# Four-layer adjacency network: the stage between the third and the fourth layer written as a pipeline over eight groups of row tiles

## The chip, the core and the metric

The kernel runs on one core of one Trainium2 chip. The metric is device time in microseconds for one execution. The version before takes 11429.62 us, the median of three runs (11420.22 to 11430.43 us). The execution that was profiled took 11455.58 us, of which the span from the first to the last instruction is 11453.8 us.

## What is computed

There are 8192 nodes with 128 features and a sparse symmetric adjacency matrix. Four layers follow one another, each `x = layernorm(x + layer(x, adj))`. Layer 0 is a graph attention with four heads, layer 1 a maximum over neighbours, layer 2 an attention with scores from x itself, layer 3 an attention on projected features. The part that the change touches is the end of layer 2 and the beginning of layer 3:

```python
x = _layernorm(x + _L2_gnn_ref(adj, x, L2_gnn_attn))   # alpha @ emb, alpha a row-wise softmax
# layer 3
h = input @ W
a_src = a[:OUT, 0]
a_dst = a[OUT:, 0]
e = leaky_relu((h @ a_src)[:, None] + (h @ a_dst)[None, :])
valid = (adj > 0) & (h.sum(axis=1) != 0)[None, :]
...
def _layernorm(x, eps=1e-5):
    return (x - mean(x)) / sqrt(var(x) + eps)
```

So this stage divides the attention's sums by their total, adds x, normalises each row of 128, multiplies by the 128 x 128 matrix W, and takes three numbers from each row of h: its product with a_src, its product with a_dst, and its plain sum.

## The kernel before

The program is a row of phases. Each phase opens its own buffers and semaphores, gives each engine a list of instructions, and ends with a barrier of all engines; nothing of the next phase starts before the last transfer of this one has landed. The phases are `operands0`, `read_and_sum0`, `finish0`, `parts1`, `maxima1`, `finish1`, `attend` (third layer, called t2), `finish2`, `attend` (fourth layer, t3) and `finish3`. The order inside a phase is the order in which the code is written; semaphores alone tie the engines together. `finish2` is the phase that changes. Its neighbours stay as they are.

The 8192 rows stand as 64 row tiles of 128: buffer `X[P, T, P]` holds row p of tile t in partition p, with T = 64. A name with the prefix `p_` in the trace is a buffer of a phase; `p_h_...` is one of `finish2`.

In `finish2` before (lines 1244 to 1306):

- SyncE issues five loads in a row (lines 1260 to 1264): U (the sums of the attention and their total, 4128 KB, in pieces of 516 bytes), the identity, X (4096 KB), W and the two halves of `a` spread over all partitions. All five count on one semaphore, `loaded`, and VectorE and TensorE wait for all of them.
- VectorE then works on all 64 tiles at once. Each instruction of it covers 128 x 8192 elements: the product with the reciprocal of the total (1291), the sum with X (1293), then `normalise` (542 to 550) with the sum of each row, the difference from the mean, the square, the sum of squares, and the product with the reciprocal root. ScalarE takes only the root (554).
- When all of X is ready, SyncE stores it to `x_3`, and `project` begins: TensorE transposes two tiles (136), ScalarE copies each out of PSUM (149), TensorE multiplies it with W (141), VectorE copies the result to h (155). This goes on in pairs, 32 times.
- VectorE multiplies all of h with each half of `a` (1298), sums the products by row (1299), and sums h itself (1301). A few small instructions (1302 to 1305) mask the scores of rows whose sum is zero.
- SyncE stores the scores as columns (1269), then all of h to `h_3` (1270), then the scores as a row: TensorE transposes them (874), ScalarE copies them (879) and SyncE stores them to `rows` (884). The phase ends when all have landed, and `attend` t3 begins with line 1023.

## Time and profile before

| figure | value |
| --- | --- |
| device time, median of three | 11429.62 us |
| device time of the profiled execution | 11455.58 us |
| its span | 11453.8 us |
| TensorE matmul busy | 9458.8 us (83% of the span) |
| VectorE busy | 9619.2 us (84%) |
| ScalarE busy | 5038.3 us (44%) |
| mean granted TensorE clock | 0.935 of full speed |

The shares are averages over ten phases, which have different limits, so they say little about one of them. `finish2` occupies the stretch from 9228.45 us (its first instruction) to 9416.27 us (the first instruction of the next phase), 187.82 us or 1.6% of the span. The readings are therefore of the timeline of this stretch, and of places elsewhere in the program where instructions of the new kinds already occur.

### The profile page before, as it was taken

Reading aid. Unit: us, or ns where it says so; the run is one execution under the profiler, and the core shown is the slowest. Engines: PE = TensorE matmul, PEld = TensorE weight load, DVE = VectorE, ACT = ScalarE, POOL = GpSimd, SP = SyncE. Lnnn points to the kernel's source line nnn. Section 1 sums busy time; section 2 is a strip of 40 time slices with the busy share of each in tenths; the row PEclk is TensorE's granted clock in tenths of the full one; section 3 lists DMA queues with packets and bytes.
Section 4 is the critical chain, followed back from the end, with each engine's and each line's share of the span. In section 5 each row is a group of like instructions: output and inputs, shape, how many; then the busy total and the mean of one; then the engine's idle time right before and its main releaser. Section 6 shows DMA issues by size and latency. Waiting matters only on the chain. (4 is left out here: it accounts for less than half of the span.)

```text
span 11453.8 us, 303826 instructions
## 1 busy us (share of the span) xinstructions
PE 9458.8 (83%) x112534; PEld 7072.6 (62%) x112904; DVE 9619.2 (84%) x10885; ACT 5038.3 (44%) x4193; POOL 3.2 (0%) x6
## 2 busy tenths in 40 slices
PE   1588888888908999999999999956999937888884
PEld 0588888888903444444444444426999927888883
DVE  3577777777968888888888888878999959999996
ACT  3555555554201111111111111107999928888883
POOL 0000000000000000000000000000000000000000
PEclk6899999999959999999999999978999969999997
DMA  6999999999432111111111111113333327777774
GB/s 214 320 288 283 284 286 286 286 284 262 107 124 63 33 32 34 34 33 33 33 34 33 34 34 33 34 56 133 101 100 100 101 101 147 152 153 153 152 153 116
DMA packets 1984010, 1498.81 MB, mean 131 GB/s; under 512 B 1675042, under 2 KB 1808674, under 8 KB 1948452
## 3 DMA queue, kind: packets, MB, share of 16 engines
q1 hardware_dynamic: 1956644, 1467.15, 50.5%
q10 hardware_dynamic: 26752, 23.54, 0.7%
q8 instruction: 378, 6.19, 0.2%
q14 instruction: 236, 1.93, 0.1%
HBM read 747.97 MB, written 338.69 MB: 95 GB/s over the span
## 5 line engine op out<-in xcount | busy, mean ns | idle before, releaser
L755 PE MATMUL p_rowv<-p_hot,p_parts 128*128 x16568 | 3789.5, 380 | 151.1 <-issue 72.9
L755 PEld LDWEIGHTS p_rowv<-p_hot,p_parts 128*128 128x128 bf16 x16920 | 1602.4, 98 | 2277.1 <-issue 494.2
L829 DVE TENSOR_TENSOR p_best<-p_rowv,p_best x2050 | 2509.2, 1224 | 313.3 <-PE p_rowv L755 238.2
L435 DVE SCALAR_TENSOR_TENSOR p_s_m<-p_s_negs,p_s_d,p_s_mask 128x1024 bf16<-128x1024 f32 x1536 | 1881.6, 1281 | 756.6 <-DMA p_s_mask<-maskn 642.8
L807 ACT CAST p_order<-p_count 128x512 bf16<-128x512 f32 x1032 | 579.6, 588 | 3684.9 <-PE p_count L746 3533.5
L471 PE MATMUL p_s_acc<-p_s_rhs,p_s_m 128*128 128x66 bf16 x49152 | 2164.4, 193 | 22.1 <-issue 22.1
L1208 PE MATMUL p_acc<-p_vals,p_wT 128*128 128x128 f32 x16384 | 2040.0, 279 | 0.0
L1208 PEld LDWEIGHTS p_acc<-p_vals,p_wT 128*128 128x128 f32 x16384 | 1950.4, 195 | 0.7
L471 PEld LDWEIGHTS p_s_acc<-p_s_rhs,p_s_m 128*128 128x128 bf16 x49152 | 1892.1, 97 | 24.2 <-issue 24.2
L820 DVE TENSOR_SCALAR p_hot<-p_order,p_turn 128x1024 bf16 x2820 | 1316.4, 481 | 215.6 <-issue 185.6
L466 PE MATMUL p_s_acc<-p_s_rhs,p_s_mask 128*128 128x132 bf16 x12288 | 1413.8, 223 | 0.0
L462 PE MATMUL p_s_acc<-p_s_rhs,p_s_mask 128*128 128x64 bf16 x4096 | 789.2, 193 | 530.8 <-DVE p_s_m L440 526.6
L1193 PE MATMUL p_pT<-p_ident,p_v 128*128 128x128 f32 x8192 | 1103.2, 279 | 136.7 <-DVE p_v L1100 72.6
L1085 DVE CUSTOM_DVE_ANT_0 p_v<-p_dall,p_neg 128x2048 f32<-128x2048 f32 x512 | 1171.2, 2288 | 21.4 <-DMA p_neg<-negn 21.1
L1094 DVE SCALAR_TENSOR_TENSOR p_v<-p_v,p_low 128x2048 f32<-128x2048 f32 x512 | 1171.1, 2287 | 13.4 <-ACT p_v L1150 13.4
L484 ACT ACTIVATE p_s_side<-p_s_negs,p_s_steep 128x1024 bf16<-128x1024 f32 x512 | 588.9, 1150 | 1308.5 <-PE p_s_acc L471 1303.5
L1147 ACT ACTIVATE p_low<-p_v,p_off 128x2048 f32<-128x2048 f32 x512 | 1028.5, 2009 | 80.7 <-DVE p_off L1069 68.3
L1150 ACT ACTIVATE p_v<-p_v,p_off 128x2048 f32<-128x2048 f32 x512 | 1027.7, 2007 | 16.7
L1157 ACT COPY p_wT<-p_pT 128x1024 f32<-128x1024 f32 x896 | 886.6, 1007 | 284.2 <-PE p_acc L1208 249.5
L1193 PEld LDWEIGHTS p_pT<-p_ident,p_v 128*128 128x128 f32 x8192 | 917.3, 143 | 148.0 <-issue 146.1
L466 PEld LDWEIGHTS p_s_acc<-p_s_rhs,p_s_mask 128*128 128x128 bf16 x12288 | 767.0, 97 | 3.1 <-issue 3.1
L462 PEld LDWEIGHTS p_s_acc<-p_s_rhs,p_s_mask 128*128 128x128 bf16 x4096 | 401.6, 98 | 555.8 <-DVE p_s_m L440 550.8
(203 smaller groups left out, 4155.4 us busy)
## 6 DMA issues: line engine op xcount, KB each, us to landing
p_s_raw<-in_adj SPq DMA_DIRECT2D x256, 1024.0 KB, 6.6
p_neg<-negn SPq DMA_DIRECT2D x512, 512.0 KB, 4.1
maskn<-p_s_one SPq DMA_DIRECT2D x256, 512.0 KB, 8.5
negn<-p_s_neg SPq DMA_DIRECT2D x256, 512.0 KB, 9.4
p_s_rhs<-rhs SPq DMA_DIRECT2D x512, 214.0 KB, 3.5
p_s_negs<-rows SPq DMA_DIRECT2D x8, 2048.0 KB, 16.4
rhs<-p_o_r SPq DMA_DIRECT2D x4, 3168.0 KB, 10.4
sums<-p_s_st ACTq DMA_DIRECT2D x8, 1584.0 KB, 16.8
```

The costliest lines, as they stand in the source:

```text
L435: nc.vector.scalar_tensor_tensor(m1[:, k % 2, hd], negs[:, ch % 2, hd], hd_cols[:, bass.ds(i * STEPS + k, 1), hd:hd + 1].rearrange("p a c ...
L462: nc.tensor.matmul(acc[:, t, U0W:U0W + T], mask[:, k, tile], rhs[:, k, RW:], start=False, stop=False, skip_group_check=True)
L466: nc.tensor.matmul(acc[:, t, W2:U0W].rearrange("p (h c) -> p h c", c=HW), mask[:, k, tile], both[:, :, 1], start=False, stop=False, skip_g ...
L471: last = nc.tensor.matmul(acc[:, t, hd * 2 * HW:(hd + 1) * 2 * HW], m1[:, k % 2, hd, tile], rhs[:, k, lo:lo + 2 * HW], start=False, stop=F ...
L755: last = nc.tensor.matmul(rowv[:, bass.ds(s % ROWS, 1), h].rearrange("p a c -> p (a c)"), parts[:, part, pair * 2 + side], hot[:, side, ba ...
L820: return nc.vector.tensor_scalar(hot[:, side, bass.ds(s % RING, 1)].rearrange("p a c -> p (a c)"), order[:, k, side], turn[:, bass.ds(rank ...
L829: nc.vector.tensor_tensor(cols_, rowv[:, bass.ds((s + ROWS - LAG) % ROWS, 1)].rearrange("p a h c -> p (a h c)"), cols_, ALU.max).then_inc( ...
L1085: nc.vector.tensor_tensor_reduce(out=v[:, n % VS], in0=dall[:, q * QW:(q + 1) * QW], in1=neg[:, n % NS], scale=1.0, scalar=4 * NEG, op0=AL ...
L1094: nc.vector.scalar_tensor_tensor(v[:, n % VS], v[:, n % VS], 0.0, low[:, n % 2], ALU.max, ALU.max, accum_out=zpart[:, t, q:q + 1]).then_in ...
L1147: nc.scalar.activation(low[:, n % 2], v[:, n % VS], ACT.Exp, bias=off[:, 1, t:t + 1], scale=SLOPE).then_inc(high_ok, 1)
L1193: last = nc.tensor.transpose(pT[:, g % PS, b * P:(b + 1) * P], v[:, n % VS, c:c + P], ident[:])
L1208: last = nc.tensor.matmul(acc[:, t % 2, :P], wT[:, g % WS, b * P:(b + 1) * P], vals[:, j], start=False, stop=j == T - 1, skip_group_check= ...
```

## The change

`finish2` is written anew for eight groups of eight row tiles (G = 8, NGR = 8).

- Loads: W, the identity and `a` come first and `a` comes as two columns instead of being spread over all partitions. U and X follow in eight pieces each, with one semaphore for each group.
- VectorE, for a group (`add`): the reciprocal of eight totals, then for each tile one instruction that multiplies U, adds X and gives the row sums as an accumulated output; then the negated mean. ScalarE squares each tile with the negated mean as bias and accumulates the sums of squares. VectorE (`norm`) makes the variance, ScalarE the root, VectorE the reciprocal, and one instruction for each tile subtracts the mean and scales.
- TensorE transposes a group of eight tiles, ScalarE copies all eight at once, TensorE multiplies each with W, and VectorE (`keep`) copies eight results at once.
- W gets three more columns, W @ a_src, W @ a_dst and W @ 1, which TensorE makes once at the start (by a transpose of W and one product). The three numbers of each row then come out of the product with W as columns 128 to 130, and the five passes over all of h are gone. The fifth small instruction, which wrote `sc[:, 2]`, is gone as well; that column now holds the row sum.
- The stores of `x_3` and `h_3` go out group by group, and the scores behind them.

The written order on VectorE is `add(g)`, `norm(g - 1)`, `keep(g - 2)`; on ScalarE, squares of g, root of g, copy of g - 1; on TensorE, transposes of g, products of g.

```diff
 
 
     def finish2(sb, ps, sem, block):
-        ident = ident_of["h"] = sb("h_ident", [P, P], F32)
-        X, tmp, stat = sb("h_X", [P, T, P], F32), sb("h_tmp", [P, T, P], F32), sb("h_stat", [P, 3, T], F32)
+        G = 8
+        NGR = T // G
+        ident = sb("h_ident", [P, P], F32)
+        X = sb("h_X", [P, T, P], F32)
         U = sb("h_U", [P, T, P + 1], F32)
-        W = sb("h_W", [P, P], F32)
+        junk = sb("h_junk", [P, G, P], F32)
+        W = sb("h_W", [P, P + 3], F32)
+        WT = sb("h_WT", [P, P], F32)
+        at = sb("h_at", [P, 3], F32)
+        xT = sb("h_xT", [P, 2, G, P], F32)
         h = sb("h_h", [P, T, P], F32)
-        at = sb("h_at", [P, 2, P], F32)
+        inv = sb("h_inv", [P, T], F32)
+        stat = sb("h_stat", [P, 5, T], F32)
         sc = sb("h_sc", [P, 5, T], F32)
-        loaded, dch, var_ok, std_ok, x_ok, x_st, sc_ok = (
-            sem("h_" + n) for n in ("loaded", "dch", "var_ok", "std_ok", "x_ok", "x_st", "sc_ok"))
+        pW = ps("h_pW", [P, SUB], F32)
+        pT = ps("h_pT", [P, G, P], F32)
+        pH = ps("h_pH", [P, G, 2 * P], F32)
+        (loaded, at_ok, wt_tr, wt_ok, wa_mm, w_ok, dch, mean_ok, ssq_ok, var_ok, std_ok, x_ok, turned, xT_ok, h_mm, h_ok, x_st,
+         sc_ok) = (sem("h_" + n) for n in (
+             "loaded", "at_ok", "wt_tr", "wt_ok", "wa_mm", "w_ok", "dch", "mean_ok", "ssq_ok", "var_ok", "std_ok", "x_ok", "turned", "xT_ok",
+             "h_mm", "h_ok", "x_st", "sc_ok"))
+        in_g = [sem(f"h_in{g}") for g in range(NGR)]
         rt, ra, rs = write_rows(lambda n: sc[:, 1], ident, sb, ps, sem, "h", 1)
-        tensor, scalar, vector = project(None, sem, ps, sb, "h", lambda t: X[:, t], W, P, h, (loaded, 80), (x_ok, 1))
         blk = block()
+
+        def group(g):
+            return slice(g * G, (g + 1) * G)
 
         @blk.sync
         def _(sp):
-            sp.dma_start(U[:], sums[:, :, :P + 1].rearrange("t p c -> p t c")).then_inc(loaded, 16)
+            sp.dma_start(W[:, :P], W3).then_inc(loaded, 16)
             sp.dma_start(ident[:], c_ident).then_inc(loaded, 16)
-            sp.dma_start(X[:], x_2).then_inc(loaded, 16)
-            sp.dma_start(W[:], W3).then_inc(loaded, 16)
-            sp.dma_start(at[:], a3.rearrange("(k c) a -> a k c", k=2).partition_broadcast(P)
-                         .rearrange("q a k c -> q (a k) c")).then_inc(loaded, 16)
-            sp.wait_ge(x_ok, 1)
-            sp.dma_start(x_3, X[:]).then_inc(x_st, 16)
+            sp.dma_start(at[:, 0:1], a3[:P]).then_inc(loaded, 16)
+            sp.dma_start(at[:, 1:2], a3[P:]).then_inc(loaded, 16)
+            for g in range(NGR):
+                sp.dma_start(U[:, group(g)], sums[group(g), :, :P + 1].rearrange("t p c -> p t c")).then_inc(in_g[g], 16)
+                sp.dma_start(X[:, group(g)], x_2[:, group(g)]).then_inc(in_g[g], 16)
+            for g in range(NGR):
+                sp.wait_ge(x_ok, g + 1)
+                sp.dma_start(x_3[:, group(g)], X[:, group(g)]).then_inc(x_st, 16)
+                sp.wait_ge(h_ok, g + 1)
+                sp.dma_start(h_3[:, group(g)], h[:, group(g)]).then_inc(x_st, 16)
             sp.wait_ge(sc_ok, 1)
             sp.dma_start(cols[:, :4], sc[:, :4]).then_inc(x_st, 16)
-            sp.dma_start(h_3, h[:]).then_inc(x_st, 16)
             rs(sp, 4)
-            sp.wait_ge(x_st, 48)
-
-        @blk.scalar
-        def _(act):
-            root(act, stat, var_ok, std_ok)
-            scalar(act)
-            ra(act)
-
-        @blk.tensor
-        def _(pe):
-            tensor(pe)
-            pe.wait_ge(sc_ok, 1)
-            rt(pe)
+            sp.wait_ge(x_st, 16 * (2 * NGR + 1))
 
         @blk.vector
         def _(dve):
             link = chain(dve, dch)
-            dve.wait_ge(loaded, 80)
-            link(nc.vector.reciprocal(stat[:, 0], U[:, :, P]))
-            link(nc.vector.tensor_tensor(tmp[:], U[:, :, :P], stat[:, 0].unsqueeze(2).broadcast_to([P, T, P]),
-                                         ALU.mult))
-            link(nc.vector.tensor_tensor(X[:], X[:], tmp[:], ALU.add))
-            normalise(dve, link, X, tmp, stat, var_ok, std_ok)
-            dve.sem_inc(x_ok, 1)
-            vector(dve)
-            for k in range(2):
-                link(nc.vector.tensor_tensor(tmp[:], h[:], at[:, k].unsqueeze(1).broadcast_to([P, T, P]), ALU.mult))
-                link(nc.vector.tensor_reduce(sc[:, k], tmp[:], AX.X, ALU.add))
-
-            link(nc.vector.tensor_reduce(stat[:, 0], h[:], AX.X, ALU.add))
-            link(nc.vector.tensor_scalar(sc[:, 3], stat[:, 0], 0.0, None, ALU.not_equal))
+
+            def add(g):
+
+                dve.wait_ge(in_g[g], 32)
+                link(nc.vector.reciprocal(inv[:, group(g)], U[:, group(g), P]))
+                for t in range(g * G, g * G + G):
+                    last = nc.vector.scalar_tensor_tensor(X[:, t], U[:, t, :P], inv[:, t:t + 1], X[:, t], ALU.mult, ALU.add,
+                                                          accum_out=stat[:, 0, t:t + 1])
+                link(last)
+                nc.vector.tensor_scalar(stat[:, 1, group(g)], stat[:, 0, group(g)], -1.0 / P, None,
+                                        ALU.mult).then_inc(mean_ok, 1)
+
+            def norm(g):
+
+                dve.wait_ge(ssq_ok, g + 1)
+                nc.vector.tensor_scalar(stat[:, 3, group(g)], stat[:, 2, group(g)], 1.0 / P, EPS, ALU.mult,
+                                        ALU.add).then_inc(var_ok, 1)
+                dve.wait_ge(std_ok, g + 1)
+                link(nc.vector.reciprocal(inv[:, group(g)], stat[:, 4, group(g)]))
+                for t in range(g * G, g * G + G):
+                    last = nc.vector.tensor_scalar(X[:, t], X[:, t], stat[:, 1, t:t + 1], inv[:, t:t + 1], ALU.add,
+                                                   ALU.mult)
+                last.then_inc(x_ok, 1)
+
+            def keep(g):
+
+                dve.wait_ge(h_mm, g + 1)
+                nc.vector.tensor_copy(h[:, group(g)], pH[:, :, :P])
+                nc.vector.tensor_copy(sc[:, 0:3, group(g)], pH[:, :, P:P + 3].rearrange("p t k -> p k t")).then_inc(h_ok, 1)
+
+            nc.vector.memset(at[:, 2:3], 1.0).then_inc(at_ok, 1)
+            dve.wait_ge(wt_tr, 1)
+            nc.vector.tensor_copy(WT[:], pW[:, :P]).then_inc(wt_ok, 1)
+            add(0)
+            dve.wait_ge(wa_mm, 1)
+            nc.vector.tensor_copy(W[:, P:], pW[:, P:P + 3]).then_inc(w_ok, 1)
+            for g in range(1, NGR + 2):
+                if g < NGR:
+                    add(g)
+                if g <= NGR:
+                    norm(g - 1)
+                if g >= 2:
+                    keep(g - 2)
+            dve.wait_ge(h_ok, NGR)
+            link(nc.vector.tensor_scalar(sc[:, 3], sc[:, 2], 0.0, None, ALU.not_equal))
             link(nc.vector.tensor_scalar(stat[:, 1], sc[:, 3], 1.0, -NEG, ALU.subtract, ALU.mult))
             link(nc.vector.tensor_tensor(sc[:, 1], sc[:, 1], stat[:, 1], ALU.add))
-            link(nc.vector.tensor_scalar(sc[:, 2], sc[:, 1], SLOPE, None, ALU.mult))
             dve.sem_inc(sc_ok, 1)
+
+        @blk.scalar
+        def _(act):
+            for g in range(NGR + 1):
+                if g < NGR:
+                    act.wait_ge(mean_ok, g + 1)
+                    for t in range(g * G, g * G + G):
+                        last = nc.scalar.activation(junk[:, t % G], X[:, t], ACT.Square, bias=stat[:, 1, t:t + 1],
+                                                    accum_out=stat[:, 2, t:t + 1])
+                    last.then_inc(ssq_ok, 1)
+                    act.wait_ge(var_ok, g + 1)
+                    nc.scalar.activation(stat[:, 4, group(g)], stat[:, 3, group(g)], ACT.Sqrt).then_inc(std_ok, 1)
+                if g:
+                    act.wait_ge(turned, g)
+                    if g > 2:
+                        act.wait_ge(h_mm, g - 2)
+                    nc.scalar.copy(xT[:, (g - 1) % 2], pT[:]).then_inc(xT_ok, 1)
+            ra(act)
+
+        @blk.tensor
+        def _(pe):
+            pe.wait_ge(loaded, 64)
+            pe.wait_ge(at_ok, 1)
+            nc.tensor.transpose(pW[:, :P], W[:, :P], ident[:]).then_inc(wt_tr, 1)
+            pe.wait_ge(wt_ok, 1)
+            nc.tensor.matmul(pW[:, P:P + 3], WT[:], at[:], start=True, stop=True).then_inc(wa_mm, 1)
+            pe.wait_ge(w_ok, 1)
+            for g in range(NGR):
+                pe.wait_ge(x_ok, g + 1)
+                if g:
+                    pe.wait_ge(xT_ok, g)
+                for b in range(G):
+                    last = nc.tensor.transpose(pT[:, b], X[:, g * G + b], ident[:])
+                last.then_inc(turned, 1)
+                pe.wait_ge(xT_ok, g + 1)
+                if g:
+                    pe.wait_ge(h_ok, g)
+                for b in range(G):
+                    last = nc.tensor.matmul(pH[:, b, :P + 3], xT[:, g % 2, b], W[:], start=True, stop=True)
+                last.then_inc(h_mm, 1)
+            pe.wait_ge(sc_ok, 1)
+            rt(pe)
 
     phase(finish2)
     attend("t3", h_3, THR)
```

VectorE, the head of `finish2` before, from its first instruction to the first copy of a product:

```order
L1290 RECIPROCAL p_h_stat<-p_h_U 128x64
L1291 TENSOR_TENSOR p_h_tmp<-p_h_U,p_h_stat 128x8192
L1293 TENSOR_TENSOR p_h_X<-p_h_X,p_h_tmp 128x8192
L542 TENSOR_REDUCE p_h_stat<-p_h_X 128x64
L543 TENSOR_SCALAR p_h_stat<-p_h_stat 128x64
L544 TENSOR_TENSOR p_h_X<-p_h_X,p_h_stat 128x8192
L545 TENSOR_TENSOR p_h_tmp<-p_h_X 128x8192
L546 TENSOR_REDUCE p_h_stat<-p_h_tmp 128x64
L547 TENSOR_SCALAR p_h_stat<-p_h_stat 128x64
L549 RECIPROCAL p_h_stat<-p_h_stat 128x64
L550 TENSOR_TENSOR p_h_X<-p_h_X,p_h_stat 128x8192
```

VectorE in the changed phase, one round of the pipeline: the end of one `keep` is followed by `add`, `norm` and `keep` of three successive groups:

```order
L1299 RECIPROCAL p_h_inv<-p_h_U 128x8
L1301 SCALAR_TENSOR_TENSOR p_h_X,p_h_stat<-p_h_U,p_h_inv,p_h_X 128x128 x8
L1304 TENSOR_SCALAR p_h_stat<-p_h_stat 128x8
L1310 TENSOR_SCALAR p_h_stat<-p_h_stat 128x8
L1313 RECIPROCAL p_h_inv<-p_h_stat 128x8
L1315 TENSOR_SCALAR p_h_X<-p_h_X,p_h_stat,p_h_inv 128x128 x8
L1322 COPY p_h_h<-p_h_pH 128x1024
L1323 COPY p_h_sc<-p_h_pH 128x3x8
```

Six instructions of 128 x 8192 (and two that reduce the same width) have become instructions of 128 x 128, sixteen in each round, and the copy of the products stands in the same round, behind the normalisation of the next group.

ScalarE around the beginning of the same phase, the difference between the two programs:

```order
-L1274 UNCONDITIONAL_BRANCH
-L554 ACT_TABLE_LOAD
-L554 ACTIVATE p_h_stat<-p_h_stat 128x64
-L149 COPY p_h_xT<-p_h_pT 128x128 x64
+L1344 UNCONDITIONAL_BRANCH
+L1350 ACTIVATE p_h_junk,p_h_stat<-p_h_X,p_h_stat 128x128 x8
+L1354 ACT_TABLE_LOAD
+L1354 ACTIVATE p_h_stat<-p_h_stat 128x8
+L1350 ACTIVATE p_h_junk,p_h_stat<-p_h_X,p_h_stat 128x128 x8
+L1354 ACTIVATE p_h_stat<-p_h_stat 128x8
+L1359 COPY p_h_xT<-p_h_pT 128x1024
```

Line 1350 is the squares, 1354 the root and 1359 the copy of the transposed tiles. The copy of a group stands behind the root of the group after it, and 64 copies of 128 x 128 have become eight of 128 x 1024. There is one table load in the changed phase too.

## Rows read from the trace of the kernel before

**Rows 1.** Busy time by stretch: us, PE, PEld, DVE, ACT, POOL, PEclk, DMA share, GB/s
```profile
9228.00:9256.00 28.00, 0.00 (x0) 0.00 (x0) 0.10 (x1) 1.28 (x1) 0.00 (x0) 0.50 1.01 310
9256.00:9319.00 63.00, 0.00 (x0) 0.00 (x0) 62.23 (x11) 0.26 (x1) 0.00 (x0) 0.50 0.00 0
9319.00:9359.00 40.00, 31.77 (x192) 23.46 (x192) 16.82 (x65) 14.13 (x64) 0.00 (x0) 0.95 0.25 106
9359.00:9403.00 44.00, 0.00 (x0) 0.00 (x0) 43.76 (x8) 0.00 (x0) 0.00 (x0) 0.52 0.00 0
```

**Rows 2.** Timeline, start of `finish2`: start us, us, engine line op [idle before <-releaser]
```profile
9228.45 0.37 SPq L1260 DMA_DIRECT2D p_h_U<-sums  x1
...
9228.87 12.78 SPq L1261 DMA_DIRECT2D p_h_ident<-in_c_ident  x1
...
9255.91 0.55 DVE L1290 RECIPROCAL p_h_stat<-p_h_U 128x64 f32<-128x64 f32 x1 [30.11 <-DMA p_h_at<-in_L_gnn_a]
```

**Rows 3.** Timeline, the passes of VectorE and the root between them
```profile
9256.49 8.69 DVE L1291 TENSOR_TENSOR p_h_tmp<-p_h_U,p_h_stat 128x8192 f32<-128x8192 f32 x1
...
9309.06 0.20 DVE L547 TENSOR_SCALAR p_h_stat<-p_h_stat 128x64 f32<-128x64 f32 x1
...
9309.58 0.55 DVE L549 RECIPROCAL p_h_stat<-p_h_stat 128x64 f32<-128x64 f32 x1 [0.32 <-ACT p_h_stat L554]
```

**Rows 4.** Timeline, the end of `finish2` and the first issue of t3
```profile
9403.20 0.20 DVE L1305 TENSOR_SCALAR p_h_sc<-p_h_sc 128x64 f32<-128x64 f32 x1
...
9403.85 0.43 SPq L1270 DMA_DIRECT2D h<-p_h_h  x1
...
9416.27 0.33 SPq L1023 DMA_DIRECT2D p_dall<-rows  x1
```

**Rows 5.** Timeline, the end of `finish1`, whose last large store is early
```profile
7777.07 0.11 DVE L960 MEMSET p_g_sc<- 128x64 f32 x1
...
7780.74 0.33 SPq L1023 DMA_DIRECT2D p_dall<-rows  x1
```

**Rows 6.** Timeline, 31 VectorE additions of 128 x 128 in `finish1`
```profile
7683.67 6.60 DVE L952 TENSOR_TENSOR p_g_X<-p_g_y,p_g_X 128x128 f32<-128x128 f32 x31 [0.69 <-PE p_g_y L933]
```

**Rows 7.** Timeline, two VectorE instructions with accumulated output, back to back
```profile
9431.97 2.29 DVE L1085 CUSTOM_DVE_ANT_0 p_v<-p_dall,p_neg 128x2048 f32<-128x2048 f32 x1 [2.72 <-DMA p_neg<-negn]
9434.19 0.08 DVE L1085 DVE_READ_ACCUMULATOR2_ANT p_part<- 128x1 f32 x1
9434.19 2.29 DVE L1085 CUSTOM_DVE_ANT_0 p_v<-p_dall,p_neg 128x2048 f32<-128x2048 f32 x1
```

**Rows 8.** Groups by line, `finish1`: VectorE instruction with two scalars | busy, mean ns
```profile
L943 DVE TENSOR_SCALAR p_g_low<-p_g_best 128x8192 f32<-128x8192 f32 x1 | 4.4, 4428 | 0.0
```

**Rows 9.** Timeline, two ScalarE activations back to back, t3
```profile
9453.04 2.00 ACT L1150 ACTIVATE p_v<-p_v,p_off 128x2048 f32<-128x2048 f32 x1
9454.95 1.99 ACT L1147 ACTIVATE p_low<-p_v,p_off 128x2048 f32<-128x2048 f32 x1
```

**Rows 10.** Timeline, t2: PSUM copies of eight tiles on VectorE and ScalarE
```profile
9190.18 1.23 DVE L1107 COPY p_wT<-p_pT 128x1024 f32<-128x1024 f32 x1 [1.16 <-PE p_pT L1193]
...
9192.79 1.01 ACT L1157 COPY p_wT<-p_pT 128x1024 f32<-128x1024 f32 x1 [0.37 <-PE p_pT L1193]
```

**Rows 11.** Timeline, TensorE: eight transposes and sixteen products, full clock, then half
```profile
9205.48 1.06 PE L1193 MATMUL p_pT<-p_ident,p_v 128*128 128x128 f32 x8 [0.30 <-PE p_acc L1208]
...
9206.44 2.00 PE L1208 MATMUL p_acc<-p_vals,p_wT 128*128 128x128 f32 x16
...
9486.32 1.95 PE L1193 MATMUL p_pT<-p_ident,p_v 128*128 128x128 f32 x8
...
9488.06 3.10 PE L1208 MATMUL p_acc<-p_vals,p_wT 128*128 128x128 f32 x16
```

**Rows 12.** Busy time by stretch, as Rows 1: a thinly used TensorE, and t3
```profile
440.00:460.00 20.00, 9.88 (x248) 9.76 (x245) 9.06 (x10) 5.89 (x4) 0.00 (x0) 0.80 1.05 267
...
9700.00:10000.00 300.00, 261.83 (x2708) 253.39 (x2707) 297.60 (x305) 245.49 (x169) 0.00 (x0) 0.97 0.73 152
```

More of the change, by code:

```diff
@@ L1268, in _ @@
             sp.wait_ge(sc_ok, 1)
             sp.dma_start(cols[:, :4], sc[:, :4]).then_inc(x_st, 16)
-            sp.dma_start(h_3, h[:]).then_inc(x_st, 16)
             rs(sp, 4)
-            sp.wait_ge(x_st, 48)
+            sp.wait_ge(x_st, 16 * (2 * NGR + 1))
+        @blk.vector
+        def _(dve):
+            link = chain(dve, dch)
+            def add(g):
[36 more added lines that the diff above has]
+            link(nc.vector.tensor_scalar(sc[:, 3], sc[:, 2], 0.0, None, ALU.not_equal))
+            link(nc.vector.tensor_scalar(stat[:, 1], sc[:, 3], 1.0, -NEG, ALU.subtract, ALU.mult))
+            link(nc.vector.tensor_tensor(sc[:, 1], sc[:, 1], stat[:, 1], ALU.add))
+            dve.sem_inc(sc_ok, 1)
@@ L1281, in _ @@
         def _(pe):
-            tensor(pe)
+            pe.wait_ge(loaded, 64)
[17 more added lines that the diff above has]
+                last.then_inc(h_mm, 1)
             pe.wait_ge(sc_ok, 1)
             rt(pe)
-        @blk.vector
-        def _(dve):
-            link = chain(dve, dch)
-            dve.wait_ge(loaded, 80)
-            link(nc.vector.reciprocal(stat[:, 0], U[:, :, P]))
-            link(nc.vector.tensor_tensor(tmp[:], U[:, :, :P], stat[:, 0].unsqueeze(2).broadcast_to([P, T, P]),
-                                         ALU.mult))
-            link(nc.vector.tensor_tensor(X[:], X[:], tmp[:], ALU.add))
-            normalise(dve, link, X, tmp, stat, var_ok, std_ok)
-            dve.sem_inc(x_ok, 1)
-            vector(dve)
-            for k in range(2):
-                link(nc.vector.tensor_tensor(tmp[:], h[:], at[:, k].unsqueeze(1).broadcast_to([P, T, P]), ALU.mult))
-                link(nc.vector.tensor_reduce(sc[:, k], tmp[:], AX.X, ALU.add))
-            link(nc.vector.tensor_reduce(stat[:, 0], h[:], AX.X, ALU.add))
-            link(nc.vector.tensor_scalar(sc[:, 3], stat[:, 0], 0.0, None, ALU.not_equal))
-            link(nc.vector.tensor_scalar(stat[:, 1], sc[:, 3], 1.0, -NEG, ALU.subtract, ALU.mult))
-            link(nc.vector.tensor_tensor(sc[:, 1], sc[:, 1], stat[:, 1], ALU.add))
-            link(nc.vector.tensor_scalar(sc[:, 2], sc[:, 1], SLOPE, None, ALU.mult))
-            dve.sem_inc(sc_ok, 1)
     phase(finish2)
```

## The prediction, made before the changed kernel was run

> **What bounds the kernel now.** I read the stage's busy time by stretch first, because the averages over ten phases say nothing of it. `finish2` is one engine after another [rows 1]: 28 us in which VectorE and TensorE do nothing and the transfers run at 310 GB/s, 63 us in which VectorE alone is busy (62.23 us) and no transfer runs, 40 us of projection in which four engines hand small tiles around, and 44 us of VectorE alone again (43.76 us). The timeline then gives the joints. The first load is issued at 9228.45 and VectorE starts at 9255.91, so loading costs 27.5 us [rows 2]. One pass of 128 x 8192 takes 8.69 us [rows 3]. The last small instruction ends at 9403.40, and t3 begins at 9416.27 [rows 4]. Of these 12.9 us most belongs to the store of all of h, which is issued only at 9403.85: in `finish1`, where nothing large is stored last, the same stretch (from 7777.18 to 7780.74) takes 3.6 us [rows 5]. The stage is 27.5 + 63.1 + 40 + 44.4 + 12.9 = 187.8 us, all of it on the path, since barriers stand at both ends. Whatever the new stage takes less than 187.8 us comes off the whole time.
>
> **The change part by part.**
>
> Five passes over h leave: 43.8 us less, and the three extra columns make each product read 131 instead of 128 columns, at most 3/128 of TensorE's part. This is the surest term. The preparation of the columns (a transpose, a copy, a small product, a copy) lies beside the load of the first groups; only its last copy, some 0.2 us, stands on VectorE's path.
>
> Loads: the first group needs W, the identity, two columns of a, and an eighth of U and X. Four small issues at about 0.43 us each (the price of an issue [rows 4]) put U's first piece at 1.8 us. All of U took 12.8 us, seen as the time for which the next issue stood blocked [rows 2]; an eighth is 1.6 us. X and the two small loads filled the rest, 9241.65 to 9255.91, 14.3 us with their landing; an eighth of the transfer is 1.5 us. With about 2 us for the last landing the first group is there at 7.0 us. The following groups come every 3.1 us, faster than any round below, so after the second they are hidden.
>
> One round on VectorE:
> - `add`: eight fused instructions of 128 columns with accumulated output. Additions of that width stand 6.60/31 = 0.213 us apart [rows 6]. An accumulated output costs a reading of 0.08 us which overlapped the next instruction: starts are 2.22 us apart where 2048 columns alone, by the slope of the 8192-column pass (1.06 ns each), need 2.17 [rows 7, 3]. I take 0.22 us each, with 0.30 as the other end (0.213 + 0.084). Eight are 1.76 (2.4), and with the reciprocal of 8, the mean and the waits between them 2.2 us (2.9).
> - Variance, root, and back: from 9309.06 to 9309.58 it took 0.52 us for 64 columns [rows 3]; I take 0.5.
> - Then ScalarE's copy of eight tiles, 1.01 us [rows 10], and TensorE's sixteen instruction pairs for eight products, 2.00 us at the full clock (2.4 GHz) and 3.10 at half (1.2 GHz) [rows 11], with the extra columns 2.1 and 3.2. With two hand-overs 3.15 or 4.3 us. Beside this VectorE does the reciprocal and eight normalising instructions: at 0.54 ns a column [rows 8] plus 0.08 us each they take 8 x 0.15 + 0.2 = 1.4 us, and 8 x 0.29 = 2.3 us at the dear end; both hide under 3.15.
> - `keep`: 1.23 us [rows 10] plus the small copy, with the wait 1.4 us.
>
> So VectorE, although the busiest engine, waits in each round for the chain root, copy, product, because in ScalarE's order the copy of group g - 1 stands behind the root of group g. The round is 2.2 + 0.5 + 3.15 + 1.4 = 7.25 us at the full clock and 8.4 at half. The squares do not bound it: an activation of 2048 columns starts 1.91 us after the one before [rows 9], a copy of 1024 takes 1.01 [rows 10]; that is 0.88 ns a column and 0.11 us fixed, 0.22 us for 128 columns. I take 0.33, since a bias from a buffer and an accumulated output may cost more than that: eight are 2.6 us, and 5.3 if each costs twice as much. They run from the end of one copy to the next variance, beside product, `keep` and `add`, 5.7 to 7.1 us.
>
> Which clock? TensorE would be busy 1.06 + 2.1 = 3.2 of 7.25 us, or 1.95 + 3.2 = 5.2 of 8.4 us. The stretch of before with a like share (9.88 of 20 us) had a mean of 0.80 [rows 12], while the projection, busy 31.8 of 40 us, had 0.95 [rows 1]. I take half, the dearer, throughout and keep the full clock as the other end.
>
> The sum at half clock, in us from the first issue: first group landed 7.0; `add` and the copy of W's columns 9.4; the second group has landed at 10.1, second `add` to 12.3; the first squares and the table load end at 13.1; root and first `norm` to 14.8. One round with `keep`, 8.4: 23.2. Five more: 65.2. A round without `add`, 6.2: 71.4. The last group needs its transposes, copy, products and `keep` behind the last-but-one products, 1.95 + 1.05 + 3.3 + 1.55 = 7.9 less the 1.4 of the `keep` beside it: 77.9. Three small instructions, 0.8: 78.7. The tail then is that of `finish1`, since only an eighth of h is still on its way: 3.6, so 82.3 us. At the full clock the same sum is 14.8 + 7.25 + 36.25 + 5.05 + 4.4 + 0.8 + 3.6 = 72.2 us.
>
> The gain is 187.8 - 82.3 = 105.5 us (115.6 at the full clock). Against the profiled execution's own 11455.6 us that gives 11350.1 us. The median of the runs is 11429.6, 26 us lower; the gain is a difference within one stage, so I subtract it from the median: 11429.6 - 105.5 = 11324 us.
>
> A rule that speaks against the change is weighed here. Additions of 128 columns stand 0.213 us apart, where 1.06 ns a column would be 0.136: 0.077 us more for each piece [rows 6]. The Trainium skill, page VectorE: DVE Perf Modes, section The TRN2 errata, says that an instruction that reads SBUF pays a fixed latency, 58 cycles on VectorE and 224 on ScalarE, and advises tiles of 512 elements or more. By it 128 columns are 194 ns on VectorE, an estimate close to the row, and `add` would be 0.2 us shorter in each round, some 1.5 us in all. On ScalarE the page's 352 cycles are an estimate of 0.29 us for each square, which stays hidden. So the rule costs the change something like 5 us a pass over 64 tiles, and there are two such passes where there were eight wide ones.
>
> **The rivals.**
>
> A. ScalarE becomes the bound. Its own round is squares, root, copy, 8s + 1.5 us for a square of s, and passes 8.4 us from s = 0.86 us. For: no row shows an activation of 128 columns with an accumulated output. At 1.2 us, some four times what I took, the round is 11.1 us and eight rounds 22 us more: phase 104 us, gain 84 us, 11346 us. Against: the fixed part [rows 9, 10] is 0.11 us, and on VectorE a reading of the accumulator costs 0.08 [rows 7].
>
> B. The groups do not overlap: the change would not do what it says, if each step waited for all before it. Then a group is 2.2 + 2.6 + 0.5 + 1.4 + 1.95 + 1.05 + 3.3 + 1.4 = 14.4 us, eight are 115 us, with 7 and 4.4 around them 127 us: gain 61 us, 11369 us. Against: in the orders of the three engines squares of g stand before the copy of g - 1 and nowhere does a wait name a later group's step.
>
> C. Slower than before: TensorE enters t3 from a longer or differently placed spell of thin use and stays at 1.2 GHz. t3 works in steps of two groups, each with eight transposes, sixteen product instructions and eight that count neighbours: 64 instructions a step, so 2708 in 300 us are 42 steps of 7.1 us, at 99% busy VectorE [rows 12]. At half clock a step takes TensorE 2 x (1.95 + 3.10) = 10.1 us and some 0.7 for the counting ones. That is 3.7 us more than 7.1, and 29 steps (some 310 us) at half clock would eat the gain. For: the clock does fall when TensorE idles. Against: before, t3 begins after stretches at 0.50 to 0.95 [rows 1] and yet shows 0.97 later [rows 12].
>
> The table load is no rival: a set of functions would have to change in each round, 1.28 us each time (the one ScalarE instruction in the first stretch [rows 1]). ScalarE's order holds one load in the phase, where it had one before.
>
> **How the numbers follow.** The forecast case, gain 90 to 122 us, has 0.82. A has 0.11, B 0.04, C 0.01; 0.02 is left for what I don't see. The case's own spread comes from the clock (10 us), `add` (6 us), the first landing (2 us), and the median's own scatter of some 5 us. The range goes from 11304 (full clock and the cheap end of each small instruction, with a fast median) to 11350, where it nearly reaches A. About 0.2%, 23 us, is what a measurement of this kernel can tell from no change. All cases but C and part of the rest are faster by more: faster 0.97, same 0.01, slower 0.02.
>
> **What would show it.** In the changed profile: from the first issue of `finish2` to the first of t3 72 to 90 us instead of 187.8; VectorE's first fused instruction some 7 us after the first issue; rounds of 7.2 to 8.5 us in which VectorE waits 1.5 to 3 us before the copy from PSUM, the releaser TensorE's products; squares done before the variance asks for them; 3.6 us between the last small instruction and t3. It would be wrong if VectorE waits longest for the squares (rival A), if the round exceeds 11 us (A or B), if the first group lands with the last one, or if the 2037.5 us from t3's first issue to the end of the span changed by more than 10 us (C).

## The result

The changed kernel takes 11325.35 us (median of four runs, 11322.14 to 11328.68) against 11430.03 us (median of four): 104.7 us less, a ratio of 0.991 with a 95% interval of 0.9893 to 0.9928. A second timing in another session gave 11335.47 against 11446.2 us, again 0.991 (0.9895 to 0.9924); one of the nine executions of the kernel before in that session was in a slow state (20765.43 us at a mean clock of 0.565) and is not in the ratio. The forecast was 11324 us.

`finish2` now runs from 9202.77 us to 9288.32 us, 85.55 us instead of 187.82: 102.3 us less in the stage alone. The rest of the program is unchanged, and what lies behind the stage shows it: from t3's first issue to the end of the span 2035.3 us, before 2037.5 (and 2035.3 when the kernel before was profiled again). The two profiled executions differ by 130 us. The 25.7 us of that which stand ahead of `finish2` are scatter between executions of the same code: over the 14 profiled executions of this document `finish2` begins between 9202.8 and 9228.5 us. The profiled execution of before was 26 us above its median.

The timeline of the changed kernel: the first load, the point where VectorE starts, parts of the rounds and the end (columns as in rows 2).

```profile
9202.77 0.33 SPq L1275 DMA_DIRECT2D p_h_W<-in_L_gnn_W  x1
...
9210.00 0.20 DVE L1299 RECIPROCAL p_h_inv<-p_h_U 128x8 f32<-128x8 f32 x1 [2.98 <-DMA p_h_X<-x]
...
9217.25 0.21 ACT L1354 ACTIVATE p_h_stat<-p_h_stat 128x8 f32<-128x8 f32 x1
...
9231.71 0.21 ACT L1354 ACTIVATE p_h_stat<-p_h_stat 128x8 f32<-128x8 f32 x1 [4.91 <-DVE p_h_stat L1310]
9231.82 0.99 ACT L1359 COPY p_h_xT<-p_h_pT 128x1024 f32<-128x1024 f32 x1
9231.95 0.20 DVE L1313 RECIPROCAL p_h_inv<-p_h_stat 128x8 f32<-128x8 f32 x1 [0.27 <-ACT p_h_stat L1354]
9232.18 2.14 DVE L1315 TENSOR_SCALAR p_h_X<-p_h_X,p_h_stat,p_h_inv 128x128 f32<-128x128 f32 x8
...
9236.42 1.04 PE L1375 MATMUL p_h_pT<-p_h_ident,p_h_X 128*128 128x128 f32 x8
9236.63 1.22 DVE L1322 COPY p_h_h<-p_h_pH 128x1024 f32<-128x1024 f32 x1 [2.30 <-PE p_h_pH L1381]
...
9241.83 3.86 PE L1381 MATMUL p_h_pH<-p_h_W,p_h_xT 128*128 128x131 f32 x16 [4.37 <-ACT p_h_xT L1359]
...
9279.75 2.05 PE L1381 MATMUL p_h_pH<-p_h_W,p_h_xT 128*128 128x131 f32 x16 [1.10 <-ACT p_h_xT L1359]
...
9281.84 1.23 DVE L1322 COPY p_h_h<-p_h_pH 128x1024 f32<-128x1024 f32 x1 [2.71 <-PE p_h_pH L1381]
...
9283.64 0.23 DVE L1341 TENSOR_TENSOR p_h_sc<-p_h_sc,p_h_stat 128x64 f32<-128x64 f32 x1
...
9288.32 0.33 SPq L1023 DMA_DIRECT2D p_dall<-rows  x1
```

VectorE waits 7.2 us for its first data, where it waited 27.5 [rows 2]. In each round, root, copy and products follow one another, and VectorE, done with its eight normalising instructions, stands 2.3 to 2.7 us before the copy from PSUM. The last small instruction is 4.45 us ahead of t3, where it was 12.9 [rows 4]. By stretch, one round after another (columns as in rows 1):

```profile
9227.66:9236.63 8.97, 5.44 (x26) 5.04 (x25) 6.29 (x31) 4.20 (x18) 0.00 (x0) 0.70 0.82 296
9236.63:9245.73 9.10, 4.73 (x26) 4.50 (x25) 6.28 (x31) 4.19 (x18) 0.00 (x0) 0.68 0.29 115
9245.73:9255.08 9.35, 5.26 (x26) 5.03 (x25) 6.28 (x31) 4.30 (x18) 0.00 (x0) 0.68 0.29 113
...
9273.13:9283.20 10.07, 6.30 (x48) 5.63 (x46) 6.38 (x17) 2.12 (x3) 0.00 (x0) 0.96 0.52 208
```

A round is 9.0 to 9.35 us, of which VectorE is busy 6.28. TensorE is busy about 5 us at a mean clock near 0.7. The mean hides two levels: the products of the first six groups, each begun after TensorE had stood still for 1.8 to 4.4 us, took 3.7 to 3.9 us at half clock (1.2 GHz), while transposes right behind them took as little as 1.04 us, at the full one (2.4 GHz). Only the products of the last two groups ran at the full clock, in 2.05 us. In the waits of the stage (engine and line, waited for whom: us in total, times, longest) the largest of VectorE inside the pipeline is that for the products:

```profile
ACT p_h_stat L1354 <- DVE p_h_stat L1310: 28.6, 7, 4.9
PEld p_h_pH L1381 <- ACT p_h_xT L1359: 26.5, 8, 4.6
PE p_h_pH L1381 <- ACT p_h_xT L1359: 24.1, 8, 4.4
DVE p_h_h L1322 <- PE p_h_pH L1381: 18.0, 8, 2.7
```

### The profile page after: what moved, and what is told of

Same layout as the page of the kernel before. It is cut to its first block and busy times, and to the rows that moved or that the text cites. A ratio compares the mean times of both kernels' runs of the same rounds, so it can differ in the third digit from the quotient of the medians.

```text
span 11323.6 us, 304174 instructions
## 1 busy us (share of the span) xinstructions
PE 9489.1 (84%) x112906; PEld 7085.5 (63%) x112907; DVE 9540.8 (84%) x11047; ACT 5053.3 (45%) x4272; POOL 3.1 (0%) x6
## 6 DMA issues: line engine op xcount, KB each, us to landing
p_s_negs<-rows SPq DMA_DIRECT2D x8, 2048.0 KB, 16.2
rhs<-p_o_r SPq DMA_DIRECT2D x4, 3168.0 KB, 10.4
```

## The experiments

A stage is measured below from the first issue of `finish2` to the first issue of t3 (line 1023). Times of whole kernels are given with the ratio to the kernel before in the same session.

### The parts of the gain

**The store of h, in the kernel before.**

```diff
+            sp.wait_ge(h_done, 1)
+            sp.dma_start(h_3, h[:]).then_inc(x_st, 16)
             sp.wait_ge(sc_ok, 1)
             sp.dma_start(cols[:, :4], sc[:, :4]).then_inc(x_st, 16)
-            sp.dma_start(h_3, h[:]).then_inc(x_st, 16)
```

> The kernel before, with one edit: h is stored to h_3 as soon as the projection has ended, ahead of the scores, instead of behind them. My theory: the 12.9 us between the last small instruction and t3 were the store of h; with it under the five passes the stretch falls to 3.6 to 4.5 us and the stage from 187.8 to 179 us, the whole time by 8 to 9 us. Rival: the barrier and the small stores cost that time by themselves, and the stage stays at 186 us or more.

The last small instruction of that run and t3's first issue, in its timeline:

```profile
9396.27 0.19 DVE L1307 TENSOR_SCALAR p_h_sc<-p_h_sc 128x64 f32<-128x64 f32 x1
...
9399.99 0.33 SPq L1023 DMA_DIRECT2D p_dall<-rows  x1
```

The tail (from the last small instruction to t3) is 3.5 us instead of 12.9, so the store of h was its price, and my theory holds for the tail. The stage, however, was 186.3 us. That is the rival's number but not its reason: the projection took 48.1 us instead of 40, with not an instruction of it changed. By stretch of this run:

```profile
9308.00:9320.00 12.00, 11.00 (x42) 8.36 (x41) 3.75 (x13) 3.36 (x14) 0.00 (x0) 0.50 0.52 220
9320.00:9330.00 10.00, 9.15 (x35) 6.74 (x34) 3.50 (x12) 2.82 (x12) 0.00 (x0) 0.50 0.00 0
9330.00:9340.00 10.00, 8.13 (x49) 6.06 (x49) 4.19 (x16) 3.46 (x17) 0.00 (x0) 0.92 0.01 2
```

TensorE, some 90% busy, stayed at 1.2 GHz for some 27 us before the clock rose. In the profile of before, where the projection begins at 9318.9, it rose some 4 us into it:

```profile
9319.00:9324.00 5.00, 4.51 (x18) 3.34 (x19) 1.17 (x4) 1.44 (x6) 0.00 (x0) 0.58 0.98 419
9324.00:9359.00 35.00, 27.27 (x176) 20.13 (x174) 15.65 (x61) 12.69 (x58) 0.00 (x0) 1.00 0.15 61
```

Whole kernel: 11434.35 us, ratio 0.9988 (0.9979 to 0.9998).

**The kernel before, run again.**

> The kernel before, without an edit: how far its stage repeats. My theory: the loads, the passes and the tail (27.5, 63 and 44, 12.9 us) repeat within 0.5 us, and the projection takes 40 to 48 us by the moment at which TensorE's clock rises (it was 40, 44 and 48 us in three programs in which it is the same work). Rival (the projection is fixed at 40 us in this program and the edits moved it): 40 us again within 1 us.

```profile
9211.95 0.37 SPq L1260 DMA_DIRECT2D p_h_U<-sums  x1
...
9403.45 0.33 SPq L1023 DMA_DIRECT2D p_dall<-rows  x1
```

Loads 27.4, tail 12.9, passes as before; the projection 43.7 us, so the stage was 191.5. The rival falls: the same program takes 40 us once and 43.7 us once. This is one profile of each, so it shows that the projection varies, not how often. It also means that the 187.8 us which the gain is counted from had the earliest rise of the clock among the four executions with the same projection; against this second profile the changed stage is some 106 us shorter, not 102.3.

**The extra columns alone, in the kernel before.**

```diff
-            for k in range(2):
-                link(nc.vector.tensor_tensor(tmp[:], h[:], at[:, k]..., ALU.mult))
-                link(nc.vector.tensor_reduce(sc[:, k], tmp[:], AX.X, ALU.add))
-            link(nc.vector.tensor_reduce(stat[:, 0], h[:], AX.X, ALU.add))
+            link(nc.vector.tensor_copy(sc[:, 0:3], h[:, :, P:].rearrange("p t k -> p k t")))
```

> The kernel before, with the extra columns of W alone: the projection makes 131 columns, and the three score rows are copied out of h instead of five passes over h. Nothing is pipelined. h now has 131 columns, so its store goes in pieces of 512 bytes. My theory (the terms of the gain add up): 43.8 us for the passes leave, a copy of 0.3 us comes, the store is perhaps 1.5 us slower: stage 144 to 146 us, whole time 42 us less. Rival (the passes are worth less, since the columns slow the hand-overs of the projection): the projection grows from 40 us to 50 and the stage is over 152 us.

The stage was 155.2 us, 32.6 less than 187.8, and not 144 to 146. It is over the rival's 152 too, but the projection did not grow to 50 us, so neither account holds; the joints say where the difference lies. The passes are gone and a copy of 0.5 us has come: 43.1 us less. The projection took 43.8 us, 3.8 more, within what it varies by itself. The columns were prepared after all loads, and VectorE begins 1.75 us later. The tail grew by 4.9 us:

```profile
9349.60 0.56 SPq L1273 DMA_DIRECT2D h<-p_h_h  x1
9350.20 12.63 SPq L884 DMA_DIRECT2D rows<-p_h_flat  x1
...
9366.93 0.32 SPq L1023 DMA_DIRECT2D p_dall<-rows  x1
```

That is the store of h in pieces of 512 bytes: it landed 16.2 us after its issue, where one with rows of 32 KB took 11.3, and the small store was blocked behind it for 12.6 us. My 1.5 us for it was too little. In the changed kernel h keeps rows of its own and the three columns go elsewhere, so this cost doesn't arise. Whole kernel: 11408.12 us, ratio 0.9967 (0.9954 to 0.9979).

**The passes put back behind the pipeline.**

```diff
+            for k in range(2):
+                link(nc.vector.tensor_tensor(tmp[:], h[:], ab[:, k]..., ALU.mult))
+                link(nc.vector.tensor_reduce(sc[:, k], tmp[:], AX.X, ALU.add))
+            link(nc.vector.tensor_reduce(sc[:, 2], h[:], AX.X, ALU.add))
```

> The changed kernel with the five passes over h put back behind the pipeline, and products of 128 columns (the three columns are not used). My theory: the passes stand alone on the path, 5 x 8.72 = 43.6 us, the last store of h hides under them (1 us less in the tail): stage 85.6 + 43 = 128 to 129 us, whole time 43 us above the changed kernel. Rival (pipelining and columns need each other, since the scores now come from the copy in each round): the rounds become shorter without the small copy by more than 0.3 us each and the stage is under 124 us.

```profile
9211.14 0.33 SPq L1278 DMA_DIRECT2D p_h_W<-in_L_gnn_W  x1
...
9340.41 0.33 SPq L1023 DMA_DIRECT2D p_dall<-rows  x1
```

Stage 129.3 us, 43.7 more than the changed kernel's, and the five passes themselves are 43.6 of them: they add up with the rest. The rounds were 8.7 to 9.2 us, so the rival falls. (Whole kernel 11380.44 us, 0.9942.)

**All loads before the first add.**

```diff
+            for q in range(1, NGR):
+                dve.wait_ge(in_g[q], 32)
             add(0)
```

> The changed kernel, in which VectorE waits for the loads of all eight groups before its first add. My theory: the first group landed 7.2 us after the first issue, the last one about 25 us after it, and everything behind moves by that: stage 85.6 + 17 to 18 = 102 to 104 us. Rival (transfers and VectorE disturb each other in the first rounds, so that rounds without transfers are faster): rounds fall below 8.7 us and the stage stays under 99 us.

```profile
9212.62 0.33 SPq L1275 DMA_DIRECT2D p_h_W<-in_L_gnn_W  x1
...
9241.70 0.20 DVE L1299 RECIPROCAL p_h_inv<-p_h_U 128x8 f32<-128x8 f32 x1 [24.74 <-DMA p_h_X<-x]
...
9318.83 0.33 SPq L1023 DMA_DIRECT2D p_dall<-rows  x1
```

Stage 106.2 us, 20.7 more; the rounds stayed at 8.7 to 9.35 us. VectorE's first instruction started 29.1 us after the first issue instead of 7.2. So loading by group is worth some 21 us, 3 more than I said, and the rival falls. (Whole kernel 11359.79 us, 0.9925.)

Together: 43.7 (passes), about 21 (loads by group) and 8.4 (tail, 12.9 to 4.45) are shown, 73 of the 102.3 us. The remaining 29 us are a difference, and no run measured them by themselves. Two things are in them: the normalising, transposing, copying and multiplying overlap, and the seven wide passes of VectorE at the head of the stage have become two narrow instructions a tile and squares on ScalarE. No run has the new instructions without the overlap, so what each of the two gives is not shown.

### The round

**The copy ahead of the root.**

```diff
                     last.then_inc(ssq_ok, 1)
-                    act.wait_ge(var_ok, g + 1)
-                    nc.scalar.activation(stat[:, 4, group(g)], ..., ACT.Sqrt).then_inc(std_ok, 1)
                 if g:
                     ...
                     nc.scalar.copy(xT[:, (g - 1) % 2], pT[:]).then_inc(xT_ok, 1)
+                if g < NGR:
+                    act.wait_ge(var_ok, g + 1)
+                    nc.scalar.activation(stat[:, 4, group(g)], ..., ACT.Sqrt).then_inc(std_ok, 1)
```

> The changed kernel with one exchange in ScalarE's order: the copy of the transposed tiles of group g - 1 stands ahead of the root of group g instead of behind it. My theory: VectorE's wait of 2.3 to 2.7 us in each round (for products that start only after root and copy) comes from that order. With the copy done early, the products run beside the next add and norm, and the round falls from 9.05 us to VectorE's own 6.3 to 6.8, or to 7.3 where TensorE at half clock (1.95 + 1.1 + 3.9 us) is late: stage 72 to 75 us instead of 85.6. Rival (the root now waits for the copy, and the chain only changes its order): rounds stay at 8.5 us or more, stage over 82 us.

Stage 75.5 us, half a microsecond over my range. Its ends, and two rounds as timeline and by stretch:

```profile
9215.78 0.33 SPq L1275 DMA_DIRECT2D p_h_W<-in_L_gnn_W  x1
...
9253.54 1.23 DVE L1322 COPY p_h_h<-p_h_pH 128x1024 f32<-128x1024 f32 x1 [0.34 <-PE p_h_pH L1382]
...
9260.12 1.22 DVE L1322 COPY p_h_h<-p_h_pH 128x1024 f32<-128x1024 f32 x1
...
9291.30 0.33 SPq L1023 DMA_DIRECT2D p_dall<-rows  x1
...
9253.54:9260.12 6.58, 2.89 (x24) 2.46 (x22) 6.20 (x31) 3.88 (x17) 0.00 (x0) 1.00 0.40 159
9260.12:9267.15 7.03, 5.79 (x26) 5.39 (x27) 6.28 (x31) 4.75 (x21) 0.00 (x0) 0.52 0.38 149
```

In these rounds the wait of 2.3 to 2.7 us before the copy from PSUM is gone or down to 0.4 us, and the round is 6.6 and 7.0 us in turn (full and half clock). VectorE, busy 6.2, is now the bound at the full clock; at half clock TensorE's products still hold it up by 0.3 to 0.4 us. This shows that the order on ScalarE made the wait.

> The changed kernel once more, without an edit, beside the next two, to see how far its stage and its whole time repeat. My theory (the stage is a chain of instruction lengths and one clock): the stage is again 84 to 87 us. Rival (the clock of TensorE decides where it rises by chance): it scatters by 4 us or more.

> The kernel with ScalarE's copy ahead of the root once more, timed in the same session as the changed kernel. My theory: the 10 us by which its stage was shorter (75.5 against 85.6 us) show in the whole time, as 8 to 12 us. Rival (they are given back in t3, whose start it does not change): under 3 us.

The changed kernel's stage was again 85.6 us, to 0.1 us, so the rival with the scatter falls there. With the copy first the stage was 75.2 us. In one session the whole kernels took 11335.47 and 11326.74 us: 8.7 us less, as the 10.4 us of the stage let expect. Over both sessions its ratio to the kernel before is 0.9895 (0.9879 to 0.9912) and 0.9898 (0.9882 to 0.9913), against 0.991 twice. It is the fastest version here, though the intervals of the ratios overlap.

**Spare work for TensorE.**

```diff
+                for b in range(16):
+                    nc.tensor.transpose(pW[:, :P], X[:, g * G + b % G], ident[:])
                 pe.wait_ge(xT_ok, g + 1)
```

> The changed kernel with 16 spare transposes behind each group's eight, into a PSUM buffer that nobody reads any more, while TensorE waits for ScalarE's copy. My theory: the clock falls because TensorE is idle about half of each round; kept busy it stays at 2.4 GHz, eight products take 2.05 us instead of 3.86, and the round falls to 7.3 us: stage 73 to 77 us. Rival (extra work only delays the products, since the clock does not follow it): rounds of 9 us or more, stage 86 us or more.

Stage 79.0 us, 6.5 less, 2 more than the end of what I gave. Five rounds by stretch, the first three not yet at the full clock:

```profile
9246.59:9255.34 8.75, 6.13 (x42) 5.89 (x41) 6.29 (x30) 4.20 (x18) 0.00 (x0) 0.80 0.90 325
9255.34:9263.45 8.11, 5.48 (x42) 5.25 (x41) 6.29 (x30) 4.06 (x18) 0.00 (x0) 0.89 0.34 131
9263.45:9271.00 7.55, 5.53 (x42) 5.29 (x41) 6.28 (x31) 3.50 (x16) 0.00 (x0) 0.89 0.35 140
9271.00:9278.30 7.30, 4.67 (x42) 4.44 (x41) 6.29 (x31) 4.20 (x20) 0.00 (x0) 1.00 0.36 144
9278.30:9285.60 7.30, 4.67 (x42) 4.43 (x41) 6.29 (x31) 4.21 (x20) 0.00 (x0) 1.00 0.36 144
```

At the full clock the round is 7.30 us, the 7.3 expected. So 6.5 of the 10 us that the order of the copy gives can also be had by more work for TensorE. (Whole kernel 11340.02 us, 0.9901.)

**Plainer small instructions.**

```diff
-  X[:, t], ALU.mult, ALU.add, accum_out=stat[:, 0, t:t + 1])
+  X[:, t], ALU.mult, ALU.add)
-  nc.vector.tensor_scalar(X[:, t], X[:, t], stat[:, 1, t:t + 1], inv[:, t:t + 1], ALU.add,
+  nc.vector.tensor_scalar(X[:, t], X[:, t], 0.01, 0.1, ALU.add,
```

> The changed kernel with plainer small instructions on VectorE: the fused one without its accumulated output (the row sums are set to one and the means are meaningless), the normalising one with two constants instead of two scalars from a buffer (rows are not normalised). My theory: the reading of the accumulator is what puts the fused instructions 0.273 us apart instead of 0.213, and pointers what puts the normalising ones 0.257 apart instead of 0.15: the distances become 0.21 to 0.22 and 0.15, and the rounds 0.4 us shorter. Rival (width and operands alone decide): both distances stay within 0.02 us.

**One scalar from a buffer less in each.**

```diff
-  nc.vector.scalar_tensor_tensor(X[:, t], U[:, t, :P], inv[:, t:t + 1], X[:, t], ...
+  nc.vector.scalar_tensor_tensor(X[:, t], U[:, t, :P], 0.01, X[:, t], ...
-  nc.vector.tensor_scalar(X[:, t], X[:, t], stat[:, 1, t:t + 1], inv[:, t:t + 1], ALU.add,
+  nc.vector.tensor_scalar(X[:, t], X[:, t], stat[:, 1, t:t + 1], 0.9, ALU.add,
```

> The changed kernel with a constant in place of the reciprocal in the fused instruction (the sums are not divided by their totals) and a constant in place of the reciprocal root in the normalising one (rows are not scaled). My theory: each scalar read from a buffer costs about 0.05 us: the fused instructions stand 0.22 us apart instead of 0.273, the normalising ones 0.20 instead of 0.257. Rival (a third operand of full width, or any scalar from a buffer at all, decides): 0.26 to 0.27 for the fused one, and the normalising one unchanged.

Both kernels leave out a part of the computation (the row sums, the division by the totals or the scaling), so only their times are of use. Each ran once.

Eight of each stand in a row; the distance of two is the span of eight less the length of one, by seven. From the run with plain instructions:

```profile
9257.61 2.19 DVE L1301 SCALAR_TENSOR_TENSOR p_h_X<-p_h_U,p_h_inv,p_h_X 128x128 f32<-128x128 f32 x8
...
9260.59 1.18 DVE L1314 TENSOR_SCALAR p_h_X<-p_h_X 128x128 f32<-128x128 f32 x8
```

and from the one with one scalar less, where the accumulated output is kept:

```profile
9225.78 0.28 DVE L1301 SCALAR_TENSOR_TENSOR p_h_X<-p_h_U,p_h_X 128x128 f32<-128x128 f32 x1
9225.99 0.08 DVE L1301 DVE_READ_ACCUMULATOR p_h_X<-p_h_U,p_h_X 128x1 f32 x1
9225.99 0.28 DVE L1301 SCALAR_TENSOR_TENSOR p_h_X<-p_h_U,p_h_X 128x128 f32<-128x128 f32 x1
...
9245.57 1.66 DVE L1315 TENSOR_SCALAR p_h_X<-p_h_X,p_h_stat 128x128 f32<-128x128 f32 x8
```

| distance, us | scalars from buffers: 0 | 1 | 2 |
| --- | --- | --- | --- |
| fused, with accumulated output | 0.213 | 0.273 | |
| fused, without it | | 0.264 | |
| normalising | 0.137 | 0.197 | 0.257 |

The lengths put in were 0.345 us (fused, one scalar; 0.341 for the normalising with two), 0.220 us (normalising, none) and 0.281 us (normalising, one). Each scalar read from a buffer costs 0.060 us, the accumulated output 0.009. My theory on the accumulator fell and the rival there was right; that on the scalars holds. The round with plain instructions was 9.02 us and not 0.4 shorter: the normalising ones were hidden, and VectorE's wait grew from 2.3 to 2.7 us to some 3.4 us instead; its stage was 83.7 us. With one scalar less in `add`, which is not hidden, the stage was 80.9 us, 4.7 less; 8 x 8 x 0.060 = 3.8 us of it are in `add`. The rest is not taken apart; products of one group took 2.97 us there, which is not the half clock of the changed kernel's 3.7 to 3.9.

**Groups of four.**

```diff
-        G = 8
+        G = 4
```

> The changed kernel with 16 groups of four tiles. My theory: in a round the fixed parts (root, hand-overs, small instructions) stay and the rest halves: add 1.6, root 0.5, copy 0.6, products 1.9 at half clock, keep 0.8 us, so 5.4 us, and 14 such rounds are longer than six of 9.05; stage 93 to 98 us. Rival (shorter fill and drain, the first group lands after 5.5 us, outweigh it): stage under 86 us.

Stage 91.1 us, the first eight rounds 5.26 us each for four tiles, at half clock, later ones 4.3 to 5.3. That is below the 93 to 98 us of my theory and above the rival's 86. It is 5.6 us longer than with eight, so the fixed parts of a round outweigh the shorter fill, if less than I said. (Whole kernel 11353.97 us, 0.9911 of that session's 11457.19; the whole time doesn't separate it from the changed kernel.)

## Why the prediction was right

The stage, in us from its first issue, predicted and measured:

| point | predicted | measured |
| --- | --- | --- |
| first group landed | 7.0 | 7.2 |
| first `norm` done | 14.8 | 17.1 |
| first `keep` done | 23.2 | 26.2 |
| five rounds later | 65.2 | 71.7 |
| `keep` of the last but one | 71.4 | 76.3 |
| last `keep` | 77.9 | 80.4 |
| small instructions | 78.7 | 81.1 |
| t3 begins | 82.3 | 85.6 |

- The five passes: 43.8 us predicted, 43.7 shown by putting them back. Right. (The five terms of the stage before add up to 187.9 as they are rounded; 187.8 is what was measured.)
- The loads: the first group at 7.0 us, measured 7.2. Right. Loading by group was worth 21 us by experiment.
- The chain in each round (root, copy, products, then `keep`) and its cause in ScalarE's order: right, and shown by moving the copy.
- The length of the round: 8.4 us predicted, 9.1 measured, outside the 7.2 to 8.5 us that were named as the sign. Mis-sized in two terms. Sixteen product instructions at half clock take up to 3.86 us and not 3.2: the 3.10 us of rows 11 that I called half clock were mixed, the granted clock in them being 0.50 up to 9490 and 0.77 in the next microsecond. And the fused instruction stands 0.273 us from the next and not 0.22, since I priced the accumulated output, which costs 0.009 us, and not the scalar from a buffer, which costs 0.060. The two make 1.1 us; some 0.4 came back, because ScalarE's copy starts beside the hand-over to VectorE and `keep` takes 1.23 us of VectorE and not 1.4. With the products at the full clock the forecast was 7.25 us, and the run with spare work has 7.30: there what the fused instruction costs more is cancelled by the same 0.4 us.
- The normalising instructions: 0.257 us apart, not 0.15. In the rounds it is hidden, as said; in the first `norm` it is not and makes 0.9 of the 2.3 us there. The squares, 0.386 us each and not 0.33, ahead of the table load, make another 0.6, and the first landing and the first `add` the rest.
- Half clock throughout: right for the products of the first six groups, wrong for those of the last two, which ran at the full clock. The delay of 6.5 us after the sixth `keep` shrank to 4.9 at the seventh and 2.5 at the last. This is luck: it cancels a good part of the mis-sized terms, so the total (3.3 us off) flatters the steps.
- The tail: 3.6 predicted, 4.45 measured. The last small store landed 2.7 us after its issue, not after the 1.8 of `finish1`. The last piece of h alone does not explain it: the runs with all loads first and with groups of four issue the same kinds of stores in the same order and have tails of 3.6 us. The cause stays open.
- Gain taken off the median: 105.5 predicted, 104.7 measured, 102.3 in the stage of the first profiles. The 2.4 us between are within the scatter of the medians and of the projection before (40.0 and 43.7 us). That the whole time came within 1.4 us of the forecast, where the stage is 3.3 us off, is luck as well.

On the rule weighed ahead: the wide passes of VectorE that became narrow are seven (five that write 128 x 8192 and two that reduce it), not eight. Additions of 128 columns were 0.213 us apart before, and so is the fused instruction when its scalar is a constant. The Trainium skill, page VectorE: DVE Perf Modes, section The TRN2 errata, puts the fixed part at 58 cycles, an estimate of 0.194 us for 128 columns; the runs have 0.213 to 0.273, so it came out low here, by up to 0.08 us an instruction. Narrow instructions came with a gain here, as seven wide passes became two narrow ones a tile and work on ScalarE; no run sets wide against narrow ones within the pipeline.

The same skill's page ScalarE: Activation LUTs, section What ACT_TABLE_LOAD costs, gives 280 ns and 0.833 ns a column for an activation with a bias from a buffer, an estimate of 0.387 us at 128 columns; the squares took 0.388. That is the length of one; in the trace the next one starts 0.386 us after it.

Of the rivals, ScalarE as the bound did not come: in the rounds it stood idle for 4.8 to 4.9 us before each root, waiting for VectorE's variance, and for 2.1 us in the second group. The groups do overlap, and t3 took the same time.

## What to carry to other kernels

When a stage between two barriers runs one engine after another, add up its joints from the timeline first: here loading, the five passes over h and the last store alone were 73 of the 102 us. In a software pipeline look at each in-order engine for an instruction that is ready early but stands behind one that waits: moving one copy ahead of one root made the round 2.3 us shorter. And price an instruction from rows with the same kinds of operands, and a clock level from a stretch whose mean says that it was at that level throughout.

## What the runs showed of the hardware

- A scalar read from a buffer adds 0.060 us to the distance of two VectorE instructions of 128 columns, two add 0.120; an accumulated output adds 0.009 although it shows as a reading of 0.08 us.
- On ScalarE the accumulated output's reading shows as 0.19 us, but the squares start 0.386 us apart and are 0.388 long, so it does not come on top of them. The activations of rows 9, without it, start 0.09 us before the one ahead has ended and the squares do not; whether the accumulated output takes that overlap, no run separates.
- The same projection took 40, 43.7, 43.8 and 48.1 us in four executions, by when TensorE's clock rose from 1.2 to 2.4 GHz: some 4, 15, 15 and 27 us after its first transpose, TensorE being some 90% busy all the while. Each time it had stood idle through the loads and passes before.
- A store of 4 MB in pieces of 512 bytes landed after 16.2 us, one with rows of 32 KB after 11.3 (one run each).
